# Dense rows and the gathering stage in one block: row numbers first, clears on GpSimd, the output weight's split behind the dense rows, values two heads at a time

## The chip, the cores and the metric

The program runs on one core of one Trainium2 chip. A core has five engines with instruction streams of their own: TensorE (PE; PEld is its weight load), VectorE (DVE), ScalarE (ACT), GpSimd (POOL) and SyncE (SP), which issues transfers. ScalarE and GpSimd issue transfers too. Transfers are cut into packets that run on 16 DMA engines. The engines meet through semaphores only. The metric is the device time of one execution in microseconds.

## The reference

One layer of graph attention with 16 heads of 64 columns over N = 4096 nodes of D = 1024 features, then a residual and a layer norm:

```
seq = (x @ W_seq).reshape(N, 16, 64)
score1, score2 = seq . a1, seq . a2                 # per head and node
scores = leaky_relu(score1[:, i] + score2[:, j], 0.2) + (1 - adj) * -65500
attn = softmax(scores, over j)
hidden = (attn @ seq).reshape(N, D) @ W_out + b_out
out = layernorm(x + elu(hidden))
```

`adj` is 0/1 with about 8 ones in a row, so nearly all rows can be computed from a short list of neighbours.

## The kernel before

Three blocks follow one another; between two blocks all engines meet.

*Block 1* (`project_search_sort`, to about 429 us) computes the projection, finds up to 24 neighbours of each row and ranks the rows by their number of neighbours. It writes the projected rows with 16 scores behind each (1040 numbers) to `seq_scratch` and a record of 64 numbers per row, neighbour indices among them, to `record_scratch`. It also loads W_out into `stage`. Few rows cannot be handled by lists; they come last in the ranking, in units of 16, and the number of units is in `ctrl`.

*Block 2* (`hard_rows`) computes these dense rows, one unit per turn of a loop. Here it turns once. VectorE and ScalarE first split W_out into a high and a low float16 half (L893, L790), 8 pieces each. Then VectorE clears `unit_weight` (L791), computes which pieces of the adjacency to fetch (`piece_at`, L800), GpSimd fetches them (`uadj`, L775), TensorE turns them (L868). For each of 8 pairs of heads VectorE makes the weights of 16 rows against all 4096 nodes: two products (L829), a maximum (L835), the product with the adjacency (L838), a sum (L842); TensorE multiplies them with the values in 32 matmuls (L880); ScalarE copies the result out (L902). SyncE loads the values in four transfers of 4 MB, four heads each, into two buffers (L761): a run of 1024 B per node. At the end VectorE divides (`uout`, L850) and GpSimd stores the 16 rows into `seq_scratch` (L780).

*Block 3* (`gather_and_finish`) handles 32 tiles of 128 rows. The tiles have 4 neighbours per row at first, then more, 11 to 14 and 18 towards the end, and a last tile with 4; 271 slots in all. For each slot GpSimd gathers 128 rows of `seq_scratch` into one of 26 ring slots of `near` (L1067), in a fixed order. For a tile VectorE computes the scores, once all its slots have landed (L1123 to L1131), ScalarE the exponent (L1286), VectorE the softmax weights and the product of each slot with them (L1151; some pairs of slots are added, L1157). TensorE turns and sums the slots in PSUM (L1229, 8 matmuls a turn); a turn frees the ring slot for the gather 26 places on. ScalarE splits the sum, TensorE multiplies it with W_out two tiles later (L1260), interleaved with the turns. GpSimd adds x through a transfer (L1073), VectorE and GpSimd do the norm, GpSimd stores (L1087). At the block's start SyncE loads the records (L1046), and ScalarE clears the 26 ring slots (L1281): 3, then 7, the first exponent, then 16.

Of the kernel before, what the change touches and what calls it, by code (L numbers as in the profile page):

```python
# [6 lines left out]
ALU = mybir.AluOpType  # L7
ACT = mybir.ActivationFunctionType
# [16 lines left out]
RING = 26  # L25
# [22 lines left out]
def gat_layer(nc, x, adj, w_seq, a1, a2, w_out, b_out, out):  # L48
# [9 lines left out]
    with outer:  # L58
        def keep(name, shape, dt):
            return outer.enter_context(nc.sbuf_tensor(name, shape, dt))  # L60

        identf = keep("identf", [P, P], F32)
        ones = keep("ones", [P, P], F32)
        powers = keep("powers", [P, NT, 2, HEADS], F32)
        max_s2 = keep("max_s2", [P, HEADS], F32)
        ctrl = keep("ctrl", [1, 2], I32)
        stage = keep("stage", [P, KT, D], F32)

        project_search_sort(nc, x, adj, w_seq, a1, a2, w_out, seq_d, rec_d, stage, identf, ones, powers, max_s2, ctrl,
                            N, D, NT, KT, ROW)  # L70
        w_hi = keep("w_out_hi", [P, KT, D], F16)
        w_lo = keep("w_out_lo", [P, KT, D], F16)
        hard_rows(nc, adj, seq_d, rec_d, stage, w_hi, w_lo, identf, ones, powers, max_s2, ctrl, N, D, NT, KT, ROW)
        gather_and_finish(nc, x, stage, w_hi, w_lo, b_out, seq_d, rec_d, out, identf, N, D, NT, KT, ROW)
# [592 lines left out]
def hard_rows(nc, adj, seq_d, rec_d, stage, w_hi, w_lo, identf, ones, powers, max_s2, ctrl, N, D, NT, KT, ROW):  # L667


    DH = D // HEADS  # L670
    QUAD = 4
    PAIRS = HEADS // 2
    PIECES = P // UNIT
    PT = NT // PIECES
    QUAD_P = 32
    LOADS = HEADS // QUAD
    with ExitStack() as ctx:
        def sb(name, shape, dt):
            return ctx.enter_context(nc.sbuf_tensor(name, shape, dt))

        def ps(name, shape, dt):
            return ctx.enter_context(nc.psum_tensor(name, shape, dt))

        def sem(name):
            return ctx.enter_context(nc.semaphore(name))

        urec = sb("urec", [UNIT, R_ALL], F32)
        piece_i = sb("piece_i", [P, 2], I32)
        piece = sb("piece", [P, 1], F32)
        of_row = sb("of_row", [P, 2], F32)  # L690
        piece_at = sb("piece_at", [P, 1], U32)
        row_at = sb("row_at", [UNIT, 1], U32)
        uadj = sb("uadj", [P, PT * P], F32)
        uadjT = sb("uadjT", [P, NT, UNIT], F32)
        bound = sb("ubound", [UNIT, HEADS], F32)
        expo = sb("uexpo", [UNIT, 2, HEADS], F32)
        scale = sb("uscale", [UNIT, 2, HEADS], F32)
        diag = sb("diag", [UNIT, 2, HEADS, UNIT], F32)
        factor = sb("factor", [P, 2, HEADS, UNIT], F32)
        values = sb("values", [P, 2, NT, QUAD * DH], F32)  # L700
        pos = sb("pos_w", [P, NT, 2, UNIT], F32)
        neg = sb("neg_w", [P, NT, 2, UNIT], F32)
        weight = sb("unit_weight", [P, 2, NT, 2, QUAD_P], F32)
        part_sum = sb("part_sum", [P, HEADS, UNIT], F32)
        recip = sb("urecip", [UNIT, HEADS], F32)
        uhid = sb("uhid", [UNIT, D], F32)
        uout = sb("uout", [UNIT, ROW], F32)
        adjT_ps = ps("uadjT_ps", [P, PT, UNIT, PIECES], F32)
        factor_ps = ps("factor_ps", [P, 2, HEADS * UNIT], F32)
        pair_ps = ps("pair_ps", [2 * QUAD_P, 2, 512], F32)  # L710
        total_ps = ps("total_ps", [UNIT, HEADS], F32)

        urec_in = sem("urec_in")
        of_row_in = sem("of_row_in")
        piece_made = sem("piece_made")
        piece_ready = sem("piece_ready")
        w_high = sem("w_out_high")
        weight_clear = sem("weight_clear")
        uadj_in = sem("uadj_in")
        expo_ready = sem("uexpo_ready")  # L720
        scale_ready = sem("uscale_ready")
        diag_ready = sem("diag_ready")
        lone_fixed = sem("lone_fixed")
        spread = sem("spread")
        turned = sem("turned")
        copied = sem("copied")
        values_in = [sem("values_in0"), sem("values_in1")]
        part_ready = sem("part_ready")
        weight_ready = sem("uweight_ready")
        sum_ready = sem("sum_ready")  # L730
        pair_done = sem("pair_done")
        pair_copied = sem("pair_copied")
        totalled = sem("totalled")
        recip_ready = sem("urecip_ready")
        unit_ready = sem("unit_ready")
        unit_out = sem("unit_out")
        carried = sem("carried_u")

        block = ctx.enter_context(nc.Block())
        seq_v = seq_d[0:N, :].rearrange("(t p) c -> p t c", p=P)  # L740
        adj_pieces = adj.rearrange("n (q c) -> (n q) c", q=PIECES)

        def number(eng):
            return eng.value_load(ctrl[0:1, 0:1], min_val=1, max_val=N // UNIT)

        def first_row(d):
            return d * -UNIT + (N - UNIT)

        @block.sync
        def _(sp):  # L750
            count = number(sp)
            with sp.Fori(0, count) as d:

                sp.dma_start(of_row[:, :], rec_d[bass.ds(first_row(d), UNIT), R_SELF:R_SELF + 2].rearrange("i (o c) -> i o c", o=1
                             ).broadcast_to([UNIT, PIECES, 2])).then_inc(of_row_in, 16)
                sp.dma_start(urec[:, :], rec_d[bass.ds(first_row(d), UNIT), :]).then_inc(urec_in, 16)
                for q in range(LOADS):
                    if q >= 2:
                        sp.wait_ge(pair_done, d * PAIRS + (2 * (q - 1) + 2))
                        sp.sem_inc(carried, 1)  # L760
                    sp.dma_start(values[:, q % 2, :, :], seq_v[:, :, q * QUAD * DH:(q + 1) * QUAD * DH]  # L761
                                 ).then_inc(values_in[q % 2], 16)
                sp.wait_ge(unit_out, (d + 1) * 16)
                sp.sem_inc(carried, 1)

        @block.gpsimd
        def _(pool):
            count = number(pool)
            pool.iota(piece_i[:, :], pattern=[[0, 2]], base=0, channel_multiplier=1).then_inc(piece_made, 1)
            pool.sem_inc(pair_done, 2)  # L770
            pool.sem_inc(pair_copied, 2)
            with pool.Fori(0, count) as d:
                pool.wait_ge(piece_ready, d + 1)
                pool.sem_inc(carried, 1)
                pool.indirect_dma_start(uadj[:, :], None, adj_pieces,  # L775
                                        bass.IndirectOffsetOnAxis(ap=piece_at[:, 0:1], axis=0),
                                        bounds_check=N * PIECES - 1).then_inc(uadj_in, 16)
                pool.wait_ge(unit_ready, d + 1)
                pool.sem_inc(carried, 1)
                pool.indirect_dma_start(seq_d, bass.IndirectOffsetOnAxis(ap=row_at[:, 0:1], axis=0),  # L780
                                        uout[:, :], None, bounds_check=2 * N - 1).then_inc(unit_out, 16)
                pool.wait_ge(unit_out, (d + 1) * 16)
                pool.sem_inc(carried, 1)

        @block.vector
        def _(dve):
            count = number(dve)
            for k in range(KT):
                dve.wait_ge(w_high, k + 1)
                dve.scalar_tensor_tensor(w_lo[:, k, :], stage[:, k, :], W_LIFT, w_hi[:, k, :], ALU.mult, ALU.subtract)  # L790
            dve.memset(weight[:, :, :, :, :], 0.0).then_inc(weight_clear, 1)  # L791
            dve.memset(uout[:, D:ROW], 0.0).then_inc(weight_clear, 1)
            dve.wait_ge(piece_made, 1)
            dve.tensor_scalar(piece_i[:, 1:2], piece_i[:, 0:1], PIECES - 1, None, ALU.bitwise_and)
            dve.drain()
            dve.tensor_copy(piece[:, :], piece_i[:, 1:2])
            dve.drain()
            with dve.Fori(0, count) as d:
                dve.wait_ge(of_row_in, (d + 1) * 16)
                dve.scalar_tensor_tensor(piece_at[:, :], of_row[:, 0:1].bitcast(U32), float(PIECES), piece[:, :],  # L800
                                         ALU.mult, ALU.add).then_inc(piece_ready, 1)
# [567 lines left out]
```

## Time and profile before

| what | value |
|---|---|
| median of 3 runs | 1182.71 us (1182.6 to 1183.75) |
| profiled execution | 1180.98 us, span 1179.1 us |
| busy: PE, DVE, POOL, ACT | 1018.8, 892.1, 771.9, 409.8 us |
| dense rows, 8 x 32 matmuls (two passes each) | 465.5 to 526.1 us |
| gathering stage, first scores to the end | 551.7 to 1179.1 us |

A row of a timeline gives the start, the length, the engine, the line and operation, what is written from what, and a count of instructions merged into it; in brackets stands how long the engine stood idle ahead of it and what ended that. Times count from the span's start.

### The profile page before, as it was taken

To read this page: it belongs to the slowest core of one execution; us is meant where nothing else is said; L and a number is where in the kernel's file an instruction comes from. 1 tells how busy PE (TensorE), PEld (TensorE's weight loads), DVE (VectorE), ACT (ScalarE), POOL (GpSimd) and SP (SyncE) were. 2 spreads that over 40 slices of the span, in tenths; PEclk is the share of its full clock that TensorE was granted. 3 is DMA by queue.
4 is the path that set the end of the run, shared out by engine and by line. 5 is a ranking of instruction groups with operands and counts; after the bars stand their busy time and mean duration, and the time that the engine had idled before them with its cause. 6 is when DMAs were issued, how large, how long until landed. Compare 5 with 4: busy or idle time off the path is not lost. (4 is left out here: it accounts for less than half of the span.)

```text
span 1179.1 us, 16916 instructions
## 1 busy us (share of the span) xinstructions
PE 1018.8 (86%) x6544; PEld 675.1 (57%) x6544; DVE 892.1 (76%) x1310; ACT 409.8 (35%) x482; POOL 771.9 (65%) x507
## 2 busy tenths in 40 slices
PE   4999998999997903980699999999999999998980
PEld 2466665666664602980455555666666666676630
DVE  6967757777769227953778999999999999996711
ACT  5155645655652130006422333332332222211231
POOL 7829969999990640005745687777788887884114
PEclk9999999999998955995699999999999999999995
DMA  8448996988899927537977999999999999995114
GB/s 351 150 167 312 360 425 257 356 320 325 326 328 312 313 79 251 182 103 223 380 231 207 266 290 296 306 305 316 325 308 333 303 365 330 356 338 139 37 36 142
DMA packets 100897, 316.89 MB, mean 269 GB/s; under 512 B 11063, under 2 KB 44855, under 8 KB 96724
## 3 DMA queue, kind: packets, MB, share of 16 engines
q0 software_dynamic: 49376, 171.59, 44.9%
q1 hardware_dynamic: 41652, 110.45, 27.6%
q10 hardware_dynamic: 9792, 33.82, 7.4%
q8 instruction: 49, 0.80, 0.3%
q14 instruction: 28, 0.23, 0.1%
HBM read 271.52 MB, written 51.97 MB: 274 GB/s over the span
## 5 line engine op out<-in xcount | busy, mean ns | idle before, releaser
L1067 POOL DMA_INDIRECT near<-seq_scratch,rec x271 | 294.7, 1087 | 121.2 <-issue 68.2
L1151 DVE TENSOR_TENSOR near<-near,weight_ps 128x1024 f32<-128x1024 f32 x271 | 317.5, 1215 | 1.1
L253 POOL TENSOR_TENSOR adj_in<-adj_in,number 128x4096 f32<-128x4096 f32 x32 | 283.1, 8923 | 31.0 <-DMA adj_in<-in_adj_dram 31.0
L1229 PE MATMUL accT<-identf,near 128*128 128x128 f32 x1760 | 234.3, 278 | 45.5 <-DVE near L1151 45.5
L1229 PEld LDWEIGHTS accT<-identf,near 128*128 128x128 f32 x1760 | 211.1, 144 | 88.7 <-DVE near L1151 47.3
L529 PE MATMUL seq_ps<-w_hi,xT_hi 128*128 128x352 f16 (+1 forms) x736 | 229.9, 321 | 8.3 <-DVE w_lo L329 7.9
L529 PE MATMUL seq_ps<-w_lo,xT_hi 128*128 128x352 f16 (+1 forms) x736 | 229.8, 321 | 0.0
L1260 PE MATMUL z_ps<-w_out_hi,hT_hi 128*128 128x512 f16 x512 | 194.7, 380 | 0.0
L1260 PE MATMUL z_ps<-w_out_lo,hT_hi 128*128 128x512 f16 x512 | 194.0, 379 | 0.0
L356 DVE MAX8 cand<-adj_in 128x8 f32<-128x1024 f32 x128 | 147.3, 1213 | 22.8 <-POOL adj_in L253 22.5
L532 PE MATMUL seq_ps<-w_hi,xT_lo 128*128 128x352 f16 (+1 forms) x736 | 156.9, 320 | 0.0
L601 ACT ACTIVATE unused<-adj_in 128x4096 bf16<-128x4096 f32 x32 | 115.8, 3619 | 63.6 <-POOL adj_in L253 63.4
L1260 PE MATMUL z_ps<-w_out_hi,hT_lo 128*128 128x512 f16 x512 | 127.6, 381 | 0.0
L529 PEld LDWEIGHTS seq_ps<-w_hi,xT_hi 128*128 128x128 f16 x736 | 72.5, 98 | 51.9 <-DVE w_lo L329 10.8
L1293 ACT ACTIVATE hT_hi<-accT 128x1024 f16<-128x1024 f32 x32 | 32.8, 1024 | 185.9 <-PE accT L1229 185.9
L532 PEld LDWEIGHTS seq_ps<-w_hi,xT_lo 128*128 128x128 f16 x736 | 72.4, 98 | 42.9 <-issue 0.5
L529 PEld LDWEIGHTS seq_ps<-w_lo,xT_hi 128*128 128x128 f16 x736 | 72.5, 98 | 40.6 <-issue 0.3
L1087 POOL DMA_INDIRECT out_dram<-stage,rec x32 | 46.1, 1442 | 65.0 <-ACT stage L1313 57.1
L337 DVE TENSOR_TENSOR xT_lo<-xT_ps,xT_hi 128x1024 f16<-128x1024 f32 x32 | 39.2, 1224 | 63.5 <-ACT xT_hi L595 63.1
L1260 PEld LDWEIGHTS z_ps<-w_out_hi,hT_hi 128*128 128x128 f16 x512 | 50.0, 98 | 56.3 <-issue 14.5
L1260 PEld LDWEIGHTS z_ps<-w_out_hi,hT_lo 128*128 128x128 f16 x512 | 50.3, 98 | 51.0 <-issue 0.6
L1260 PEld LDWEIGHTS z_ps<-w_out_lo,hT_hi 128*128 128x128 f16 x512 | 50.2, 98 | 42.4
(188 smaller groups left out, 1123.3 us busy)
## 6 DMA issues: line engine op xcount, KB each, us to landing
adj_in<-in_adj_dram SPq DMA_DIRECT2D x32, 2048.0 KB, 9.2
seq_scratch<-blank SPq DMA_DIRECT2D x32, 520.0 KB, 12.4
xin<-in_x_dram ACTq DMA_DIRECT2D x32, 512.0 KB, 9.7
values<-seq_scratch SPq DMA_DIRECT2D x4, 4096.0 KB, 15.0
seq_scratch<-seq ACTq DMA_DIRECT2D x28, 520.0 KB, 8.8
near<-seq_scratch,rec POOLq DMA_INDIRECT x271, 6.4
stage<-in_L_gnn_W_seq_dram SPq DMA_DIRECT2D x8, 512.0 KB, 10.7
stage<-in_L_gnn_W_out_dram SPq DMA_DIRECT2D x1, 4096.0 KB, 25.7
```

What stands on the lines that cost most here:

```text
L253: pool.tensor_tensor(adj_in[:, t % ADJS, :], adj_in[:, t % ADJS, :], number[:, :], ALU.mult).then_inc(is_numbered, 1)
L337: dve.tensor_tensor(xT_lo[:, buf, :, :].rearrange("p (b k) i -> p b k i", b=2), xT_ps[:, :, :, :], xT_hi[:, buf, :, :].rearrange("p (b k) ...
L356: mx = dve.max(cand[:, 0, 8 * q:8 * (q + 1)], adj_in[:, t % ADJS, q * QN:(q + 1) * QN])
L529: pe.matmul(seq_ps[:, par, c, 0:width], xT_hi[:, buf, k, :], part[:, k, c * width:(c + 1) * width], start=(k == 0 and part is w_hi), stop= ...
L532: mm = pe.matmul(seq_ps[:, par, c, 0:width], xT_lo[:, buf, k, :], w_hi[:, k, c * width:(c + 1) * width], start=False, stop=(k == KT - 1))
L601: act.activation(unused[:, :], adj_in[:, t % ADJS, :], ACT.Sign, accum_out=degree[:, t:t + 1]).then_inc(summed, 1)
L1067: pool.indirect_dma_start(near[:, n % RING, :], None, seq_d, bass.IndirectOffsetOnAxis(ap=rec[:, TILES[i], s:s + 1].bitcast(U32), axis=0), ...
L1087: pool.indirect_dma_start(out, own_rows(i), y[:, i % STAGE, :], None, bounds_check=N - 1).then_inc(out_stored[i % STAGE], 16)
L1151: dve.tensor_tensor(rows, rows, weight[:, i % 2, s, :].rearrange("p (h o) -> p h o", o=1).broadcast_to([P, HEADS, DH]), ALU.mult).then_inc ...
L1229: mm = pe.matmul(accT[:, par, c, :], near[:, ring(i, u[0]), c * P:(c + 1) * P], identf[:, :], start=(j == 0 and c % 4 == 0), stop=(j == le ...
L1260: mm = pe.matmul(z_ps[:, c, :], rows[:, par, k, :], part[:, k, c * 512:(c + 1) * 512], start=False, stop=(j == PER - 1))
L1293: act.activation(hT_hi[:, par, :, :], accT[:, par, :, :], ACT.Copy, scale=H_LIFT).then_inc(hT_high, 1)
```

## The change

Blocks 2 and 3 become one. The dense rows' buffers now lie in the first 20 ring slots of `near` and in `accT` and `z_ps`. VectorE computes the row numbers first; the low halves of W_out follow behind the dense rows. GpSimd makes the clears. ScalarE loads the records and the bias at the start, makes two high halves ahead of the dense rows and six behind, and clears 4 ring slots. The values come in eight transfers of 2 MB, two heads each (512 B per node), into three buffers. The ring has 24 slots. The loop over pairs is written out, and the three products of the first pair stand ahead of the wait for the adjacency.

```diff
-RING = 26
+RING = 24
...
+    LOADS = 3
+    UNCLEARED = 20
...
+        spare = near[:, 0:UNCLEARED, :].rearrange("p r c -> p (r c)")
+        sizes = [LOADS * NT * 2 * DH, 2 * NT * 2 * QUAD_P, NT * 2 * UNIT, NT * 2 * UNIT, 2 * HEADS * UNIT, N // PIECES,
+                 NT * UNIT, HEADS * UNIT]
...
+                for g in range(PAIRS):
+                    if g >= LOADS:
+                        sp.wait_ge(pair_done, u * PAIRS + (g - LOADS + 1))
+                        sp.sem_inc(carried, 1)
+                    sp.dma_start(values[:, g % LOADS, :, :], seq_v[:, :, g * 2 * DH:(g + 1) * 2 * DH]
+                                 ).then_inc(values_in[g % LOADS], 16)
...
+            pool.memset(uout[:, D:ROW], 0.0)
+            pool.memset(unit_weight[:, :, :, :, :], 0.0).then_inc(unit_clear, 1)
+            pool.memset(rest, 0.0).then_inc(unit_clear, 1)
...
-                if n < RING:
-                    pool.wait_ge(ring_clear, n + 1)
-                else:
+                if UNCLEARED <= n < RING:
+                    pool.wait_ge(ring_clear, n - UNCLEARED + 1)
+                if n >= RING:
                     pool.wait_ge(unit_turned, TURNED_AT[n - RING])
...
+            def w_low(first, last):
+                for k in range(first, last):
+                    dve.wait_ge(w_high, k + 1)
+                    dve.scalar_tensor_tensor(w_lo[:, k, :], stage[:, k, :], W_LIFT, w_hi[:, k, :],
+                                             ALU.mult, ALU.subtract).then_inc(w_split, 1)
...
+                unit_parts(u, 0)
+                dve.wait_ge(uadj_in, (u + 1) * 16)
...
+            w_low(0, KT)
             dve.wait_ge(const_made, 5)
...
+            act.dma_start(rec[:, :, :], rec_d.rearrange("(t p) r -> p t r", p=P)).then_inc(rec_in, 16)
+            act.dma_start(b_in[:, :], b_out.partition_broadcast(2)).then_inc(bias_in, 16)
+            for k in range(2):
+                act.activation(w_hi[:, k, :], stage[:, k, :], ACT.Copy, scale=W_LIFT).then_inc(w_high, 1)
...
-            for r in range(3, 10):
+            act.wait_ge(const_made, 5)
+            for k in range(2, KT):
+                act.activation(w_hi[:, k, :], stage[:, k, :], ACT.Copy, scale=W_LIFT).then_inc(w_high, 1)
+            for r in range(UNCLEARED, RING):
                 clear(r)
             exponent(0)
-            for r in range(10, RING):
-                clear(r)
```

VectorE at the start of the dense rows, before:

```order
324 L744 ISA x2
325 L790 SCALAR_TENSOR_TENSOR w_out_lo<-stage,w_out_hi 128x1024 x8
326 L791 MEMSET unit_weight 128x4096
327 L792 MEMSET uout 16x16
328 L794 TENSOR_SCALAR piece_i<-piece_i 128x1
329 L796 CAST piece<-piece_i 128x1
330 L798 UNCONDITIONAL_BRANCH
331 L798 ISA
332 L800 SCALAR_TENSOR_TENSOR piece_at<-of_row,piece 128x1
```

And now; `near` here is the part of the ring that holds the dense rows' buffers, and `accT` holds the factors:

```order
324 L875 ISA x2
325 L1062 TENSOR_SCALAR piece_i<-piece_i 128x1
326 L1064 CAST piece<-piece_i 128x1
327 L1066 UNCONDITIONAL_BRANCH
328 L1066 ISA
329 L1068 SCALAR_TENSOR_TENSOR piece_at<-of_row,piece 128x1
335 L1083 COPY near<-accT 128x512
337 L1046 TENSOR_TENSOR near<-near,powers 128x1024 x2
339 L1052 TENSOR_TENSOR near<-near 128x1024
340 L1088 TENSOR_SCALAR near<-near,of_row 128x512
```

The eight low halves and the clear have left the place ahead of `piece_at`, and three products stand ahead of L1088, the first instruction that needs the adjacency.

ScalarE behind the dense rows, before, from the first clears to the second exponent (L1286):

```order
220 L1281 ACTIVATE near<-zero 128x1040 x3
221 L1320 ACTIVATE b_high<-b_two 2x1024
222 L1281 ACTIVATE near<-zero 128x1040 x7
223 L1286 ACTIVATE weight_ps<-score 128x64
224 L1281 ACTIVATE near<-zero 128x1040 x16
225 L1286 ACTIVATE weight_ps<-score 128x80
226 L1293 ACTIVATE hT_hi<-accT 128x1024
```

And now, where L1256 is the exponent and L1251 the clear:

```order
223 L1300 ACTIVATE b_high<-b_two 2x1024
224 L1303 ACTIVATE w_out_hi<-stage 128x1024 x6
225 L1251 ACTIVATE near<-zero 128x1040 x4
226 L1256 ACTIVATE weight_ps<-score 128x64
227 L1256 ACTIVATE weight_ps<-score 128x80
228 L1263 ACTIVATE hT_hi<-accT 128x1024
```

Of 26 clears 4 are left, all ahead of the first exponent, and six high halves of W_out stand ahead of them.

## Rows read from the trace of the kernel before

**Rows 1.** The timeline of all engines around the dense rows, 420 to 520 us.

```profile
435.61 0.66 SPq L754 DMA_DIRECT2D of_row<-record_scratch  x1
...
436.37 9.17 DVE L790 SCALAR_TENSOR_TENSOR w_out_lo<-stage,w_out_hi 128x1024 f16<-128x1024 f32 x8 [18.62 <-ACT w_out_hi L893]
...
436.98 59.65 SPq L761 DMA_DIRECT2D values<-seq_scratch  x4
...
450.37 0.16 DVE L800 SCALAR_TENSOR_TENSOR piece_at<-of_row,piece 128x1 uint32<-128x1 uint32 x1 [0.26 <-issue]
...
451.51 1.14 POOL L775 DMA_INDIRECT uadj<-in_adj_dram,piece_at  x1 [16.04 <-DVE piece_at L800]
...
457.68 0.49 DVE L815 TENSOR_SCALAR uadj<-uadj,of_row 128x512 f32<-128x512 f32 x1 [5.66 <-DMA uadj<-in_adj_dram,piece_at]
...
459.44 0.69 DVE L819 COPY uadjT<-uadjT_ps 128x512 f32<-128x512 f32 x1 [0.67 <-PE uadjT_ps L868]
460.58 1.23 DVE L829 TENSOR_TENSOR pos_w<-factor,powers 128x1024 f32 x1 [0.44 <-DVE uadjT L819]
...
464.23 1.22 DVE L838 TENSOR_TENSOR unit_weight<-pos_w,uadjT 128x1024 f32<-128x1024 f32 x1
...
465.51 30.65 PE L880 MATMUL pair_ps<-values,unit_weight 128*64 128x128 f32 x256 [6.10 <-DVE unit_weight L838]
...
475.33 0.42 ACT L902 COPY uhid<-pair_ps 16x64 f32 x2 [24.09 <-PE pair_ps L880]
...
498.08 22.13 PE L880 MATMUL pair_ps<-values,unit_weight 128*64 128x128 f32 x201 [1.92 <-DMA values<-seq_scratch]
```

**Rows 2.** DMA queues, 437 to 461 us: packets, MB, share of 16 engines.

```profile
q1 hardware_dynamic: 7610, 7.60, 100.1%
```

**Rows 3.** DMA queues, 533 to 541 us, while the records are loaded.

```profile
q1 hardware_dynamic: 1044, 1.06, 56.7%
```

**Rows 4.** DMA issues of the whole run: count, KB, median us to landing.

```profile
of_row<-record_scratch SPq DMA_DIRECT2D x1, 1.0 KB, 2.0
...
uadj<-in_adj_dram,piece_at POOLq DMA_INDIRECT x1, 6.1
seq_scratch<-uout,row_at POOLq DMA_INDIRECT x1, 2.6
```

**Rows 5.** GpSimd's groups by form: busy us, mean ns.

```profile
L242 POOL IOTA number<- 128x4096 int32 x1 | 3.5, 3539 | 0.0
```

**Rows 6.** The timeline of all engines, 515 to 600 us.

```profile
526.35 0.42 ACT L902 COPY uhid<-pair_ps 16x64 f32 x2 [6.58 <-PE pair_ps L880]
...
527.45 1.21 DVE L850 TENSOR_TENSOR uout<-uhid,urecip 16x1024 f32<-16x1024 f32 x1
529.60 0.90 POOL L780 DMA_INDIRECT seq_scratch<-uout,row_at  x1 [76.95 <-DVE uout L850]
...
545.60 0.99 POOL L1067 DMA_INDIRECT near<-seq_scratch,rec  x1 [0.30 <-issue]
...
551.67 0.23 DVE L1123 TENSOR_TENSOR score<-near,offset 128x64 f32<-128x64 f32 x1 [8.57 <-DMA near<-seq_scratch,rec]
...
568.49 0.24 DVE L1140 TENSOR_REDUCE row_sum<-weight_ps 128x16 f32<-128x80 f32 x1 [5.68 <-ACT weight_ps L1286]
```

**Rows 7.** The timelines of DVE, GpSimd and PE, near 1029 us.

```profile
1028.76 1.22 DVE L1162 SCALAR_TENSOR_TENSOR stage<-stage 128x1024 f32<-128x1024 f32 x1
...
1028.87 1.96 POOL L1067 DMA_INDIRECT near<-seq_scratch,rec  x1 [0.30 <-issue]
...
1030.33 1.04 PE L1229 MATMUL accT<-identf,near 128*128 128x128 f32 x8
```

**Rows 8.** The timeline of VectorE, 1025 to 1105 us: its waits for gathers.

```profile
1039.26 0.39 DVE L1123 TENSOR_TENSOR score<-near,offset 128x224 f32<-128x224 f32 x1 [1.50 <-DMA near<-seq_scratch,rec]
...
1071.47 0.53 DVE L1123 TENSOR_TENSOR score<-near,offset 128x176 f32<-128x176 f32 x2 [9.29 <-DMA near<-seq_scratch,rec]
```

**Rows 9.** Busy us and (instructions) of PE, PEld, DVE, ACT, POOL; clock, DMA.

```profile
620.00:700.00 80.00, 80.00 (x452) 46.10 (x450) 71.74 (x108) 26.33 (x41) 53.50 (x50) 1.00 0.85 253
```

More of the change, by code:

```diff
@@ L926, in units, with gather_and_finish @@
     return order
-def gather_and_finish(nc, x, stage, w_hi, w_lo, b_out, seq_d, rec_d, out, identf, N, D, NT, KT, ROW):
+def gather_and_finish(nc, x, adj, stage, w_hi, w_lo, b_out, seq_d, rec_d, out, identf, ones, powers, max_s2, ctrl,
+                      N, D, NT, KT, ROW):
     DH = D // HEADS
@@ L946, in gather_and_finish @@
     TURNED_AT = {BASE[i] + s: FIRST_UNIT[i] + j + 1 for i in range(NT) for j, u in enumerate(UNITS[i]) for s in u}
-    PAIRS = [(i, u) for i in range(NT) for u in UNITS[i] if len(u) == 2]
+    SUMMED = [(i, u) for i in range(NT) for u in UNITS[i] if len(u) == 2]
     def scores_at(i):
@@ L1006, in gather_and_finish @@
         minus = sb("minus", [P, P], F16)
+        urec = sb("urec", [UNIT, R_ALL], F32)
+        piece_i = sb("piece_i", [P, 2], I32)
+        piece = sb("piece", [P, 1], F32)
+        of_row = sb("of_row", [P, 2], F32)
+        piece_at = sb("piece_at", [P, 1], U32)
+        row_at = sb("row_at", [UNIT, 1], U32)
+        bound = sb("ubound", [UNIT, HEADS], F32)
+        expo = sb("uexpo", [UNIT, 2, HEADS], F32)
+        scale = sb("uscale", [UNIT, 2, HEADS], F32)
+        recip = sb("urecip", [UNIT, HEADS], F32)
+        diag = sb("udiag", [UNIT, 2, HEADS, UNIT], F32)
+        uout = sb("uout", [UNIT, ROW], F32)
+        uhid = uout[:, 0:D]
+        spare = near[:, 0:UNCLEARED, :].rearrange("p r c -> p (r c)")
+        sizes = [LOADS * NT * 2 * DH, 2 * NT * 2 * QUAD_P, NT * 2 * UNIT, NT * 2 * UNIT, 2 * HEADS * UNIT, N // PIECES,
+                 NT * UNIT, HEADS * UNIT]
+        starts = [sum(sizes[:i]) for i in range(len(sizes) + 1)]
+        assert starts[-1] <= UNCLEARED * ROW
+        rest = spare[:, starts[-1]:UNCLEARED * ROW]
+        values, unit_weight, pos_w, neg_w, factor, uadj, uadjT, part_sum = (
+            spare[:, u:v] for u, v in zip(starts, starts[1:]))
+        values = values.rearrange("p (b t c) -> p b t c", b=LOADS, t=NT)
+        unit_weight = unit_weight.rearrange("p (b t h i) -> p b t h i", b=2, h=2, i=QUAD_P)
+        pos_w = pos_w.rearrange("p (t h i) -> p t h i", h=2, i=UNIT)
+        neg_w = neg_w.rearrange("p (t h i) -> p t h i", h=2, i=UNIT)
+        factor = factor.rearrange("p (s h i) -> p s h i", s=2, h=HEADS)
+        uadjT = uadjT.rearrange("p (t i) -> p t i", t=NT)
+        part_sum = part_sum.rearrange("p (h i) -> p h i", h=HEADS)
         weight_ps = ps("weight_ps", [P, 2, 512], F32)
@@ L1011, in gather_and_finish @@
         z_ps = ps("z_ps", [P, CH, 512], F32)
+        adjT_ps = accT[:, 0, 0:PT, :].rearrange("p c (i q) -> p c i q", q=PIECES)
+        factor_ps = accT[:, 0, PT:KT, :].rearrange("p (s c) i -> p s (c i)", s=2)
+        pair_ps = [z_ps[0:2 * QUAD_P, b, 0:2 * DH] for b in range(2)]
+        total_ps = accT[0:UNIT, 1, 0, 0:HEADS]
+        urec_in = sem("urec_in")
+        of_row_in = sem("of_row_in")
+        piece_made = sem("piece_made")
+        piece_ready = sem("piece_ready")
+        w_high = sem("w_out_high")
+        w_split = sem("w_out_split")
+        unit_clear = sem("unit_clear")
+        uadj_in = sem("uadj_in")
+        expo_ready = sem("uexpo_ready")
+        scale_ready = sem("uscale_ready")
+        diag_ready = sem("diag_ready")
+        lone_fixed = sem("lone_fixed")
+        spread = sem("spread")
+        turned = sem("turned")
+        copied = sem("copied")
+        values_in = [sem(f"values_in{b}") for b in range(LOADS)]
+        part_ready = sem("part_ready")
+        uweight_ready = sem("uweight_ready")
+        sum_ready = sem("sum_ready")
+        pair_done = sem("pair_done")
+        pair_copied = sem("pair_copied")
+        totalled = sem("totalled")
+        unit_ready = sem("unit_ready")
+        unit_out = sem("unit_out")
+        carried = sem("carried_u")
         rec_in = sem("rec_in")
@@ L1056, in _ @@
             pool.wait_ge(const_made, 5)
+            with pool.Fori(0, count) as u:
+                pool.wait_ge(piece_ready, u + 1)
+                pool.sem_inc(carried, 1)
+                pool.indirect_dma_start(uadj[:, :], None, adj_pieces,
+                                        bass.IndirectOffsetOnAxis(ap=piece_at[:, 0:1], axis=0),
+                                        bounds_check=N * PIECES - 1).then_inc(uadj_in, 16)
+                pool.wait_ge(unit_ready, u + 1)
+                pool.sem_inc(carried, 1)
+                pool.indirect_dma_start(seq_d, bass.IndirectOffsetOnAxis(ap=row_at[:, 0:1], axis=0),
+                                        uout[:, :], None, bounds_check=2 * N - 1).then_inc(unit_out, 16)
+                pool.wait_ge(unit_out, (u + 1) * 16)
+                pool.sem_inc(carried, 1)
             def own_rows(i):
```

357 lines of the change are left out of this document (127 added, 230 removed).

## The prediction

> **What bounds the kernel now.** I read three views: the timeline of the stretch around the dense rows, the DMA view, and the waits of the gathering stage. The reader is to see two different regimes.
>
> The dense rows run from 435 to 528.7 us, the end of uout [rows 1, 6]. They have a head, a body and a tail. In the head VectorE first makes the low halves of the output weight (8 pieces from 436.37) and a clear, and only at 450.37 the row numbers; the adjacency rows are asked for at 451.51 and used at 457.68; the first product waits until 465.51 [rows 1]. The body is eight pairs of heads. The first takes 475.33 - 465.51 = 9.8 us; the other seven reach 526.35, where one wait of 1.92 us for values is inside, so (526.35 - 475.33 - 1.92) / 7 = 7.0 us each [rows 1, 6]. VectorE needs about the same per pair, so neither hides much behind the other. The tail is the way from uout's end to the first gathered scores: 551.67 - 528.66 = 23.0 us [rows 6], in which the result is stored, one block ends, the next begins, the records are loaded and four gathers come in.
>
> The gathering stage has no single bound. From 620 to 700 us TensorE has no pause in 80 us and VectorE is busy for 71.7 [rows 9]; near the end VectorE waits for gathers, 1.50 us at 1039.26 and 9.29 us at 1071.47 [rows 8], while GpSimd issues one gather after the other.
>
> **The change part by part.** Durations are those of the profiled execution, 1180.98 us (span 1179.1); the median of the runs is 1182.71, so 1.7 us are added at the end.
>
> *Head.* The 8 low halves and the clear leave VectorE's path; the clear goes to GpSimd, which the trace shows only in small sizes; writing 4096 columns with another operation cost it 3.5 us [rows 5], and I take that, so GpSimd is ready at about 435.6 + 3.5 + 1.5 (my allowance for the small clears and constants) = 440.6. It may be 2 us either way, and either is covered only if VectorE's other work is longer. The row numbers need of_row, issued at 435.61 and landing 2.0 us later [rows 1, 4], so VectorE asks by 438.5 and GpSimd issues at about 440.8 instead of 451.51. Landing after 6.1 us [rows 4]: 446.9. Meanwhile the factors and the three products of pair 0 (460.58 to 464.23, 3.65 us [rows 1]) are done ahead of that wait, by about 448.0. Then the fix of the rows, the turn and the copy, 460.13 - 457.68 = 2.45 us with the copy's end, and the weight of 1.22 us: first product at about 452.0. Gain 13.5 us.
>
> *Body.* The 1.92 us wait may go, since loads are half as large and three deep. 452.0 + 9.8 + 7 x 7.0 = 510.8, and uout 2.3 us after that (528.66 - 526.35): 513.1 instead of 528.66, a gain of 15.5. What can be late instead is the load. Each piece is now 512 B, not 1024. While only such loads ran, 7610 packets of 1 KB took 100.1% of 16 engines for 24 us, 50.5 ns each [rows 2]; the record load, whose pieces are 256 B, took 56.7% of 8 us for 1044 packets of 1 KB, 69.5 ns, or 17.4 ns per piece [rows 3]. A piece of 512 B lies between: at best half of 50.5, 25.3; at worst two of 17.4, 34.8; on the line between the two rows 28.4. Each engine has 4096 / 16 = 256 pieces per load: 6.5, 8.9 or 7.3 us. I take 7.3. The eighth load lands at 437.0 + 2.0 (as of_row) + 4.5 (the record load, now beside it: 1044 x 69.5 ns / 16) + 0.8 (the adjacency rows) + 8 x 7.3 = 502.7, and the last pair wants it at 452.0 + 9.8 + 6 x 7.0 = 503.8. So it is just hidden. At 8.9 us it lands at 515.5, 11.7 too late.
> The Trainium skill, page DMA: Bandwidth & Descriptors, section Specifications, puts the smallest transfer at line rate at 512 B. By that rule the load would cost 6.5 us and the sum would stay as it is; no row here has 512 B, so nothing yet agrees or disagrees.
>
> *Tail.* Row records are loaded at the start, no block ends, and the first 20 ring slots need no clear. After uout GpSimd starts its store 0.94 us later, it lands after 2.6 [rows 4, 6], and 0.7 us allowed for the loop's end gives the first gather at +4.2; the fourth starts 3 x 1.30 us later, +8.1. In the trace the fourth is issued at 545.60 and used at 551.67, 6.07 us [rows 6]: scores at +14.2 instead of +23.0, 8.8 us less.
> VectorE spends that time on the eight low halves, 9.2 us [rows 1], so the last ends at +9.2 and 5.0 us are left for the small constants that follow. ScalarE's six high halves and four clears begin ahead of uout. All this lies under the gathers' landing; were it to come out, VectorE's work would cost only what passes +14.2.
> But it is not free for GpSimd. A gather's issue of 0.99 us became 1.96 when it began at 1028.87 inside a VectorE operation with two operands in SBUF, which ended at 1029.98; the gather ended 0.85 us after that [rows 7]. The low halves are eight such operations back to back, exactly where the first gathers are issued. At the best each gather slips in between: no loss. At the worst the first waits for the last, ending at +10.1 rather than +5.2: 4.9 us. I take 3, two to three gathers held by one operation each: gain 5.8 us.
> The Trainium skill, page SBUF — State Buffer, section SBUF: two separate sides, says that VectorE and GpSimd share a port pair that whoever starts first holds for its whole instruction, a two-input VectorE operation among them, and it speaks against putting this work beside GpSimd's gathers. The row agrees for a single operation; who wins between operations in a row it does not show, and by the rule's letter the loss could be anywhere up to the 4.9.
>
> *Clears.* ScalarE cleared 16 slots between the first two exponents, and VectorE stood 5.68 us for the second at 568.49 [rows 6]. With 4 clears before the first exponent that wait goes. What is late next is TensorE, which from there on has no pause [rows 9], so the gain counts as far as TensorE's stream starts earlier. Bounds 0 and 5.7; I take 5.0, as its first output product follows the second tile's last turn.
>
> *Ring of 24.* A gather may go out when the slot 24 back, not 26, is turned. The gather at 1028.87 is number 246 of the order; the slot 24 back from it is turned by the eight matmuls of 1030.33, which end at 1031.37 [rows 7]. So it could go out 2.5 us later at the earliest. GpSimd has no pause there beyond the 0.30 us between issues [rows 7], so the last gather for the wait at 1039.26 is 2.5 us late too, and the wait at 1071.47 can grow by as much again [rows 8]. Bounds 0 (lateness eaten by gathers that land faster) and 5.0; I take 4. Earlier tiles' gathers land well before use, and there it costs nothing.
>
> *Sum.* 15.5 + 5.8 + 5.0 - 4.0 = 22.3 us. 1180.98 - 22.3 = 1158.7, and with 1.7 for the median 1160.4.
>
> **Rivals.**
> *A. Loads bound the dense rows.* Pieces of 512 B at 34.8 ns. For it: the sum above leaves only 1.1 us to spare. Against: the line between the rows. 1160.4 + 11.7 = 1172.1 at the most.
> *B. TensorE and the ring swallow the front gain.* The clears' 5.0 is not passed on, the ring costs 5.0 and the gathers are held for 4.9: 5.0 + 1.0 + 1.9 = 7.9 us more, 1168.3. For it: TensorE without a pause [rows 9]. Against: its stream begins behind those very turns.
> *C. A and B together:* 1160.4 + 11.7 + 7.9 = 1180.0, at the edge of no change.
> *D. Slower: each piece costs a packet whatever its size,* 50.5 ns. Place: the values' loads. A load is 12.9 us, the last lands at 547.5, uout ends at 556.8 instead of 513.1: 1204. It decides against the change from 10.2 us per load, 40 ns per piece, on. Against: 256 B pieces at 17.4 ns [rows 3].
> *E. Nothing is held and the ring is deep enough:* 3 + 4 + 0.7 us better, 1152.7.
>
> **How the numbers follow.** Forecast 0.57, A 0.13, B 0.12, C 0.03, D 0.04, E 0.11. The likeliest one's own range is 1153 to 1168. From 1150 to 1174 holds all but C, D and the outer ends. 0.2% or 2.4 us is about what a measurement tells from no change. Forecast, A, B and E are faster: 0.93. Within: 0.02 of C. Slower: D and the rest of C, 0.05.
>
> **What would show it.** In the changed profile: the adjacency request near 441 and the first product near 452 (head); pairs 7.0 us apart without waits for values, the last copy near 511 (body), and packets of values near 57 ns per KB; first scores about 17 us after uout, with the first gathers' issues longer than 1 us beside the low halves (tail); no wait for the second exponent (clears); waits for gathers of 3 to 4 us and about 11 us before the last two large tiles' scores (ring). The prediction is wrong if TensorE waits for values in most pairs, if scores come 20 us or later after uout, or if VectorE waits for gathers before the largest tiles as well.

## The result, and the profile after

| | before | after |
|---|---|---|
| time, median (range) | 1182.6 us (1179.2 to 1183.75), 5 runs | 1172.9 us (1169.59 to 1174.08), 5 runs |
| ratio, 95% interval | | 0.9917 [0.9896, 0.9937] |
| the profiled execution | 1180.98 us, span 1179.1 | 1174.08 us, span 1172.3 |

The kernel became 9.7 us faster; 22.3 us were forecast. The direction was right and the size was not: less than half of it came.

The two traces are best compared from the issue of of_row on, the first transfer of the dense rows. It stands at 435.61 us before [rows 1] and at 436.67 us after, and in the other traces of this study anywhere from 432.00 to 436.70. The block ahead of it is the same code in all of them, so that this spread is none of the change's. From of_row to the end of the span it took 1179.1 - 435.61 = 743.5 us before and 1172.3 - 436.67 = 735.6 after: 7.9 us less. Cut at four marks:

| stretch | before | after | gain | forecast |
|---|---|---|---|---|
| of_row's issue to uout's end (head and body) | 93.05 | 81.09 | 12.0 | 15.5 |
| to the first scores (tail) | 23.0 | 22.5 | 0.5 | 5.8 |
| to the first product with the output weight (clears) | 29.0 | 24.3 | 4.7 | 5.0 |
| to the end (ring of 24) | 598.5 | 607.7 | -9.3 | -4.0 |
| sum | 743.5 | 735.6 | 7.9 | 22.3 |

Each row has its lines below.

**Head.** The timeline of the changed kernel, start in us, length, engine and line, what it works on, and in brackets the idle time ahead with what ended it:

```profile
436.41 0.90 ACTq L1286 DMA_DIRECT2D rec<-record_scratch  x1
436.67 0.64 SPq L884 DMA_DIRECT2D of_row<-record_scratch  x1
...
442.68 0.16 DVE L1068 SCALAR_TENSOR_TENSOR piece_at<-of_row,piece 128x1 uint32<-128x1 uint32 x1 [5.70 <-DMA of_row<-record_scratch]
443.82 1.10 POOL L912 DMA_INDIRECT near<-in_adj_dram,piece_at  x1 [2.93 <-DVE piece_at L1068]
...
456.65 0.69 PE L1225 MATMUL z_ps<-near 128*64 128x128 f32 x2 [2.23 <-DVE near L1101]
```

VectorE stands for of_row until 442.68, 6.0 us after its issue instead of the 2.0 of [rows 4]. ScalarE's load of all records went out 0.26 us ahead of it, and in the DMA view of 438 to 442.6 us its queue (q10) takes nearly all of the 16 engines (packets, MB, share of 16 engines):

```profile
q10 hardware_dynamic: 986, 1.00, 101.6%
```

GpSimd's clears are not what it waits for: GpSimd itself stands 2.93 us for the piece numbers. The first product comes at 456.65, not near 452.

**Body.** The DMA view of 470 to 500 us, while only values are loaded (packets, MB, share of 16 engines):

```profile
q1 hardware_dynamic: 17035, 8.69, 119.9%
```

This is 16 x 30 / 17035 = 28.2 ns a piece of 512 B, at 290 GB/s; the line between two rows had given 28.4 (a share over 100% says that packets overlap on an engine, so the rate is taken from the count). Pairs of heads follow 7.0 us apart and no product waits for values; the loads' traffic ends near 505 us and the last pair starts at 508.4, where 502.7 and 503.8 had been forecast.

**Tail.** The timeline again:

```profile
516.55 1.21 DVE L1113 TENSOR_TENSOR uout<-uout,urecip 16x1024 f32<-16x1024 f32 x1
517.69 9.15 DVE L1057 SCALAR_TENSOR_TENSOR w_out_lo<-stage,w_out_hi 128x1024 f16<-128x1024 f32 x8
518.70 9.06 POOL L917 DMA_INDIRECT seq_scratch<-uout,row_at  x1 [73.78 <-DVE uout L1113]
...
530.46 1.04 POOL L931 DMA_INDIRECT near<-seq_scratch,rec  x1 [2.71 <-issue]
...
540.29 0.22 DVE L987 TENSOR_TENSOR score<-near,offset 128x64 f32<-128x64 f32 x1 [10.58 <-DMA near<-seq_scratch,rec]
```

The row to look at is GpSimd's store of uout: its issue takes 9.06 us where it took 0.90 [rows 6]. It begins 1.0 us into VectorE's eight low halves and ends 0.92 us after the last of them. All gathers stand behind it, and VectorE then waits 10.58 us for the first.

**Clears.** VectorE no longer stands for the second exponent (5.68 us in [rows 6]): its sum at 551.90 has no wait. The last line is the first product with the output weight; in the kernel before it stands at 580.65 (PE L1254).

```profile
541.51 0.23 ACT L1256 ACTIVATE weight_ps<-score 128x64 f32<-128x64 f32 x1 [15.28 <-DVE score L995]
547.34 0.24 ACT L1256 ACTIVATE weight_ps<-score 128x80 f32<-128x80 f32 x1 [5.60 <-DVE score L995]
551.90 0.23 DVE L1004 TENSOR_REDUCE row_sum<-weight_ps 128x16 f32<-128x80 f32 x1
...
564.57 0.38 PE L1192 MATMUL z_ps<-b_pair,lift 2*128 2x512 f16 x1
```

**Ring of 24.** From its first product with the output weight on TensorE has no pause for 437.6 us in either kernel, with the same number of matmuls. The columns of this view are those of [rows 9]; the first row is the kernel before, the second the changed one:

```profile
580.65:1018.29 437.64, 437.64 (x2616) 272.18 (x2615) 411.24 (x588) 131.83 (x199) 326.45 (x302) 1.00 0.93 302
564.57:1002.20 437.63, 437.63 (x2616) 272.11 (x2616) 408.42 (x579) 131.06 (x197) 330.70 (x300) 1.00 0.94 303
```

So what is gained ahead of the first product comes whole to the late tiles, and the 9.3 us are lost behind that stretch. VectorE's waits for gathers between 995 and 1075 us in the changed kernel:

```profile
1005.76 0.38 DVE L987 TENSOR_TENSOR score<-near,offset 128x208 f32<-128x208 f32 x1 [2.78 <-DMA near<-seq_scratch,rec]
1032.77 0.46 DVE L987 TENSOR_TENSOR score<-near,offset 128x80 f32<-128x80 f32 x2 [5.38 <-DMA near<-seq_scratch,rec]
1062.77 0.53 DVE L987 TENSOR_TENSOR score<-near,offset 128x240 f32<-128x240 f32 x2 [6.88 <-DMA near<-seq_scratch,rec]
```

Three waits, 15.0 us, where before had two, 10.8 [rows 8], and the first is a tile that did not wait before. Over the run a gather's issue takes 1128 ns on average where it took 1087.

TensorE stands behind these waits, once before (first line) and twice after:

```profile
1074.97 1.97 PE L1229 MATMUL accT<-identf,near 128*128 128x128 f32 x8 [5.00 <-DVE near L1151]
1036.26 1.97 PE L1167 MATMUL accT<-identf,near 128*128 128x128 f32 x8 [4.40 <-DVE near L1015]
1066.27 1.97 PE L1167 MATMUL accT<-identf,near 128*128 128x128 f32 x8 [3.91 <-DVE near L1015]
```

Towards the end of each of these waits its granted clock falls to the lower of its two levels, 1.2 from 2.4 GHz, and TensorE goes on at that (0.50 in the column ahead of the last two; first row before, the others after):

```profile
1074.80:1078.20 3.40, 3.23 (x12) 2.34 (x13) 3.33 (x6) 2.34 (x4) 0.22 (x1) 0.50 0.02 5
1035.40:1042.20 6.80, 5.95 (x22) 4.34 (x23) 6.70 (x9) 2.72 (x4) 2.18 (x3) 0.50 0.97 359
1066.10:1069.50 3.40, 3.23 (x12) 2.35 (x13) 3.33 (x6) 2.34 (x4) 0.49 (x1) 0.50 0.10 35
```

The eight matmuls of a turn take 1.97 us there and 1.04 at the higher level [rows 7]. By estimate from these rows TensorE so loses half of its busy time in them, 1.6 us before and 4.6 after. With its waits, 5.0 and 8.3 us, that is 6.3 of the 9.3 us.

### The profile page after: what moved, and what is told of

Its sections match the earlier page's. It is cut to its first block and busy times, and to the rows that moved or that the text cites. A ratio compares the mean times of both kernels' runs of the same rounds, so it can differ in the third digit from the quotient of the medians.

```text
span 1172.3 us, 16837 instructions
## 1 busy us (share of the span) xinstructions
PE 1022.4 (87%) x6544; PEld 677.2 (58%) x6544; DVE 889.3 (76%) x1308; ACT 388.9 (33%) x461; POOL 785.5 (67%) x510
## 5 line engine op out<-in xcount | busy, mean ns | idle before, releaser
L931 POOL DMA_INDIRECT near<-seq_scratch,rec x271 | 305.8, 1128 | 120.9 <-issue 74.0
L1263 ACT ACTIVATE hT_hi<-accT 128x1024 f16<-128x1024 f32 x32 | 32.8, 1024 | 171.6 <-PE accT L1167 171.6
L951 POOL DMA_INDIRECT out_dram<-stage,rec x32 | 43.6, 1362 | 60.3 <-ACT stage L1283 52.0
```

The source lines that it names most:

```text
L931: pool.indirect_dma_start(near[:, n % RING, :], None, seq_d, bass.IndirectOffsetOnAxis(ap=rec[:, TILES[i], s:s + 1].bitcast(U32), axis=0), ...
L951: pool.indirect_dma_start(out, own_rows(i), y[:, i % STAGE, :], None, bounds_check=N - 1).then_inc(out_stored[i % STAGE], 16)
L1263: act.activation(hT_hi[:, par, :, :], accT[:, par, :, :], ACT.Copy, scale=H_LIFT).then_inc(hT_high, 1)
```

## The experiments

Ten kernels, in three groups of runs beside the kernel before, whose median was 1181.9, 1182.5 and 1182.1 us there. "From of_row" is the profiled execution's stretch from of_row's issue to the end of its span: 743.5 us before, 735.6 for the changed kernel.

### The store held by the low halves

**lows_from_psum.** The same eight operations in the same place, with the second operand in PSUM:

```
-  dve.scalar_tensor_tensor(w_lo[:, k, :], stage[:, k, :], W_LIFT, w_hi[:, k, :], ...
+  dve.scalar_tensor_tensor(w_lo[:, k, :], stage[:, k, :], W_LIFT, accT[:, 0, :, :] ...
```

> The changed kernel, but the eight low halves are made with the accumulator in PSUM as second operand in place of the high halves in SBUF: their values are not those of the reference, their number, length (1.15 us) and place are the same. Theory: GpSimd's store of the dense rows (9.06 us long in the changed kernel) is held by VectorE operations with two operands in SBUF, one behind the other. Then here the store's issue takes about 0.9 us, the first gather starts some 4.5 us after uout's end instead of 12.7, and the first scores come about 15 us after it instead of 22.5; the whole is about 7 us faster than the changed kernel. Rival: the store is slow for a reason of its own (its transfer, ScalarE's high halves beside it, the end of the loop); then it takes 9 us here too and nothing changes.

Its timeline:

```profile
515.79 9.12 DVE L1057 SCALAR_TENSOR_TENSOR w_out_lo<-stage,accT 128x1024 f16<-128x1024 f32 x8
516.80 0.90 POOL L917 DMA_INDIRECT seq_scratch<-uout,row_at  x1 [73.30 <-DVE uout L1113]
520.39 1.04 POOL L931 DMA_INDIRECT near<-seq_scratch,rec  x1 [2.70 <-issue]
...
530.35 0.22 DVE L987 TENSOR_TENSOR score<-near,offset 128x64 f32<-128x64 f32 x1 [2.72 <-DMA near<-seq_scratch,rec]
```

VectorE works as long (9.12 us), and the store's issue is back at 0.90. So it is not the length of VectorE's work, nor ScalarE's high halves, which run beside it here too, but the two operands in SBUF. (With its place the second operand changes its type, float16 to float32; VectorE's time stays the same.) One run of 1165.21 us; from of_row 728.1, 7.5 less than the changed kernel.

**lows_in_gap.** VectorE's low halves are moved ahead of the totals, where it stood 10.61 us in the changed kernel's trace (ScalarE's high halves go into the loop with them):

```
+                for k in range(2, KT):                      # ScalarE, behind the exponent in the loop
+                    act.activation(w_hi[:, k, :], ...
+                w_low(0, KT)                                # VectorE, ahead of the totals
-            w_low(0, KT)                                    # VectorE, behind uout
```

> The changed kernel, with the eight low halves moved to the 10.6 us in which VectorE waits for the last pair and the totals, and the last six high halves right behind the first exponent of the dense rows. Theory (the store and the first gathers are held by the low halves): the dense rows end as before the move (uout at 517.8 or up to 0.5 us later), the store's issue takes 0.9 us, first scores about 14.5 us after uout, 8 us earlier than in the changed kernel; of these 7 to 8 us arrive at the end, since GpSimd is what paces the late tiles: about 1165.5 us. Rival (TensorE sets the end of the gathering stage and had 16 us of gain already): the scores come 8 us earlier, but the end moves by less than 3 us.

```profile
504.24 9.16 DVE L1057 SCALAR_TENSOR_TENSOR w_out_lo<-stage,w_out_hi 128x1024 f16<-128x1024 f32 x8
...
514.77 1.21 DVE L1114 TENSOR_TENSOR uout<-uout,urecip 16x1024 f32<-16x1024 f32 x1
...
516.92 1.10 POOL L917 DMA_INDIRECT seq_scratch<-uout,row_at  x1 [73.34 <-DVE uout L1114]
520.72 1.04 POOL L931 DMA_INDIRECT near<-seq_scratch,rec  x1 [2.70 <-issue]
...
530.62 0.22 DVE L987 TENSOR_TENSOR score<-near,offset 128x64 f32<-128x64 f32 x1 [11.94 <-DMA near<-seq_scratch,rec]
```

1165.34 us (1159.88 to 1167.31), ratio to before 0.9854 [0.983, 0.9878]; 7.6 us faster than the changed kernel. Scores come 530.62 - 515.98 = 14.6 us after uout, where the prediction's sum without the hold had 14.2. VectorE waits 11.94 us there and it costs nothing, because that is the gathers' own way.

### The row numbers behind the record load

**records_later.** ScalarE's record load waits for the two small ones, and the bias load moves to SyncE behind the values:

```
+ sp.dma_start(b_in[:, :], b_out.partition_broadcast(2))     # behind the loop over values
...
- act.dma_start(rec[:, :, :], ...)                           # ahead of the first high halves
- act.dma_start(b_in[:, :], ...)
...
+ act.wait_ge(of_row_in, 16)                                 # behind them
+ act.wait_ge(urec_in, 16)
+ act.dma_start(rec[:, :, :], ...)
```

> The changed kernel with the dense stage's two small record loads left alone at the start: ScalarE issues the 128 tiles' record load only when both have landed, and the bias load moves to SyncE behind the last values. Theory (the first record load, of_row, waited behind the 128 tiles' record load on the 16 DMA engines: 6.0 us in the changed kernel against the 2.0 us that I had taken): of_row lands within 2.5 us, the gather of the adjacency pieces is issued 3.5 to 4 us earlier, the first product and the dense rows' end come 3 to 4 us earlier, and the kernel takes 1168.5 to 1170.5 us. Rival (the values' loads set the start of the products, so the record load's place is nothing): the first product within 1 us of where it was, the kernel within 1 us of the changed kernel, and the values land later for it.

```profile
432.62 0.65 SPq L884 DMA_DIRECT2D of_row<-record_scratch  x1
...
434.63 0.16 DVE L1069 SCALAR_TENSOR_TENSOR piece_at<-of_row,piece 128x1 uint32<-128x1 uint32 x1 [1.70 <-DMA of_row<-record_scratch]
...
435.65 0.87 ACTq L1291 DMA_DIRECT2D rec<-record_scratch  x1
...
437.97 1.10 POOL L913 DMA_INDIRECT near<-in_adj_dram,piece_at  x1 [1.13 <-issue]
...
449.82 0.47 PE L1226 MATMUL z_ps<-near 128*64 128x128 f32 x1 [2.23 <-DVE near L1102]
```

of_row lands 2.0 us after its issue, and the first product comes 17.2 us after it instead of 20.0: 2.8 us, less than the 3 to 4 expected, because GpSimd now is late with its own clears (its gather follows them with no wait but 1.13 us of issue). The bias load, which moved as well, is no rival: in the changed kernel's trace its 8 KB pass between 445.2 and 446.0 us, when of_row has landed. From of_row 731.8, 3.8 less. By the medians it is 1171.13 us (1166.16 to 1173.79), ratio 0.9906 [0.9885, 0.9927], which alone does not tell 1172.9 from 1169; the pair below does.

**gap_and_later.** Both repairs.

> The changed kernel with two repairs: the low halves of the output weight are taken into VectorE's wait ahead of the totals (the high halves into the loop), and the record load waits for the two small ones. Theory: the two gains add, 7.6 of the first and 3 to 4 of the second: 1161 to 1163 us. Rival (a gain at the front is lost again in the gathering stage, whose late tiles go by the ring of 24): less than 1.5 us over the first repair alone, 1164 us or more.

1160.66 us (1157.62 to 1162.08), ratio 0.9816 [0.9794, 0.9838]: 4.7 us below the first repair alone. From of_row 723.9, 4.2 less than it. The gains add, and a gain at the front is not lost in the gathering stage. That this is close to the 1160.4 forecast for the change is chance: against the kernel before the tail gains 8.1 us here where 5.8 were forecast, and the last stretch loses 9.3 where 4.0 were.

### The ring

**before_ring24.** The kernel before, with `RING = 24` for 26.

> The kernel before with 24 ring slots in place of 26 and nothing else. Theory (GpSimd issues without a pause from about tile 20 on, and the ring sets by how much it is ahead when that begins): two slots less cost two slots' time of the middle tiles, about 4.6 us, with 2 to 4 more in the last tiles: 1187 to 1191 us against 1182.6, with waits for gathers before the scores of the tiles with 13, 14 and 18 slots of some 3, 5 and 10 us. Rival (the late loss of the changed kernel comes from gathers' issues that happen to fall together with VectorE's two-operand operations): within 2 us of the kernel before.

1188.87 us (1184.44 to 1191.52), ratio 1.0065 [1.0045, 1.0085]: 7.0 us slower. From of_row 747.9, 4.4 more; and with two slots fewer to clear its second exponent comes 14.7 us after the first scores instead of 16.6, so the ring itself cost about 6.3 (7.5 from the first product on). Its waits for gathers, late in the run:

```profile
1015.10 0.38 DVE L1123 TENSOR_TENSOR score<-near,offset 128x208 f32<-128x208 f32 x1 [2.41 <-DMA near<-seq_scratch,rec]
1043.40 0.46 DVE L1123 TENSOR_TENSOR score<-near,offset 128x80 f32<-128x80 f32 x2 [6.69 <-DMA near<-seq_scratch,rec]
1073.79 0.53 DVE L1123 TENSOR_TENSOR score<-near,offset 128x240 f32<-128x240 f32 x2 [7.29 <-DMA near<-seq_scratch,rec]
```

The same three tiles as in the changed kernel, 16.4 us against 10.8 [rows 8]: the third wait is the ring's doing, and nothing else of the change is needed for it. TensorE stands twice here too, 3.86 us up to 1046.88 and 4.25 up to 1077.29, and goes on at a granted clock of 0.50 both times.

**after_ring22.** The changed kernel with `RING = 22`.

> The changed kernel with 22 ring slots in place of 24 and nothing else. Theory (ring): again about 4.6 us for two slots and 2 to 4 more in the last tiles, 1177.5 to 1182 us, while the first project of TensorE and its turns up to tile 20 stay where they are. Rival (collisions, not the ring): 1173 us within 2.

1183.59 us (1178.13 to 1186.62), ratio 1.0005 [0.9987, 1.0022]: 10.7 us slower than with 24, a little more than expected, and all of the change's gain is gone. Now six tiles wait, from 770 us on: 1.39, 3.78, 3.10, 5.36, 5.86 and 11.00 us, 30.5 in all. The second pair of slots costs more than the first.

**ring_26.** The changed kernel with 26 slots; the dense rows' small tiles move into the ring's last slots to make room:

```
-RING = 24
+RING = 26
-        uout = sb("uout", [UNIT, ROW], F32)
+        uout = spare[0:UNIT, at:at + ROW]
...
```

> The changed kernel with the gather ring back at 26 slots; to make room uout, the diagonal, and the dense rows' small tiles lie in the ring's last slots. Theory (with two slots fewer the late gathers are issued some 4 us later each, and it is this that the last tiles lose): 5 to 9 us faster than the changed kernel, 1164 to 1168 us, nothing of it before tile 20. Rival (GpSimd's own rate of issue and its collisions with VectorE pace the late tiles, the ring's depth no longer): within 2.5 us of the changed kernel, 1170.5 to 1173.

```profile
1024.71 0.39 DVE L987 TENSOR_TENSOR score<-near,offset 128x224 f32<-128x224 f32 x1 [2.33 <-DMA near<-seq_scratch,rec]
1054.61 0.59 DVE L987 TENSOR_TENSOR score<-near,offset 128x176 f32<-128x176 f32 x2 [6.97 <-DMA near<-seq_scratch,rec]
...
1058.18 1.97 PE L1168 MATMUL accT<-identf,near 128*128 128x128 f32 x8 [6.11 <-DVE near L1015]
```

1165.21 us (1163.82 to 1167.28), ratio 0.9852 [0.9828, 0.9876]; 7.7 us faster than the changed kernel, from of_row 729.6, 6.1 less. VectorE's waits fall from 15.0 to 9.3 us, which is most of it, and TensorE stands once, as before the change.

**all_three.** All repairs together.

> The changed kernel with all three repairs: low halves in the wait ahead of the totals, the record load behind the two small ones, the ring back at 26 slots. Theory: the gains add, 7.6 + 3.5 + 5 to 9 below 1172.9: 1152.5 to 1157 us, which is also about the time that I had forecast for nothing held. Rival (the late tiles are paced by GpSimd's issue, so that the ring's and the front's gains overlap): 1158 to 1163 us.

1157.63 us (1153.79 to 1158.19), ratio 0.9774 [0.975, 0.9798]: the fastest version, 25 us below the kernel before. The median lies between the two expectations. From of_row 719.8, 15.8 less than the changed kernel, of 7.5 + 3.8 + 6.1 = 17.4 that the three gave one by one. They add but for about 2 us.

### The clears put back

From the first gather on, the traces of the kernels with equal rings differed by about 2 us at most (637.9 us before and 635.9 in ring_26), although the clears' step had shown 4.7 at the first product. So I supposed that the gathering stage gives that step back, and tested it.

**idle_acts_24 and idle_acts_26.** Sixteen idle writes on ScalarE between the first two exponents, in the changed kernel and in ring_26:

```
+ for r in range(16):
...
+     act.activation(e[:, r % 2, :], zero[:, 0:1].broadcast_to([P, D]), ACT.Copy).then_inc(idle, 1)
...
```

> The changed kernel (ring of 24) with sixteen idle writes of 128x1024 put on ScalarE between the first and the second exponent, where the kernel before had sixteen clears of the ring (15.4 us): the delay that my step on the clears counted at 5.0 us is put back, and nothing else. Both theories expect the second exponent some 10 us later and the first product with the output weight 4.5 to 5 us later. Theory (from the first gather on the stage goes by GpSimd's chain of gathers and the ring, so that a delay of VectorE at the second tile is made up by the end): the kernel 0.5 to 2.5 us slower than the changed kernel, 1173.5 to 1175.5 us. Rival (the forecast's step: the 5.0 us stand to the end): 1177 to 1179 us.

> The same sixteen idle writes in the kernel with the ring of 26 slots, which took 1165.2 us. Theory (made up by the end): 0.5 to 2.5 us slower, 1165.7 to 1167.7 us. Rival (the 5.0 us stand to the end where the ring leaves more room): 1169.5 to 1171 us.

The trace of idle_acts_24:

```profile
539.14 15.22 ACT L1317 ACTIVATE stage<-zero 128x1024 f32<-128x1024 f32 x16
...
554.66 0.24 DVE L1005 TENSOR_REDUCE row_sum<-weight_ps 128x16 f32<-128x80 f32 x1 [4.81 <-ACT weight_ps L1257]
...
566.35 0.38 PE L1193 MATMUL z_ps<-b_pair,lift 2*128 2x512 f16 x1
```

The first product comes 566.35 - 537.75 = 28.6 us after the first scores, against 24.3 without the writes: 4.3 us. In idle_acts_26 it comes 571.08 - 541.56 = 29.5 us after them, against 23.5 in ring_26: 6.0 us. The medians are 1177.43 us (ratio 0.9956 [0.9939, 0.9974]), 4.5 above the changed kernel, and 1173.14 us (0.9921 [0.9901, 0.9941]), 7.9 above ring_26; from of_row 2.7 and 4.4 more. My supposition, that all but 0.5 to 2.5 us is made up, falls; the forecast's step stands in the main. By the traces a part is given back: from the first product to the end these kernels take 606.6 and 599.3 us, 1.2 and 2.1 less than without the writes. The medians show none of that; 7.9 is more than the delay itself and above what either theory expected.

## Why the prediction was wrong, step by step

**Head and body: right in kind, 3.5 us short.** The order of events was as told. of_row was priced at 2.0 us from a trace in which it was alone; I counted the record load's 4.5 us against the values and not against the small load beside it, with which it started. records_later gives 2.0 again, and 2.8 us of the 3.5 in the first product. The values' term came out right, 28.2 ns a piece for 28.4, and rivals A and D fall: no product waits. That the median lies near A's 1172.1 is chance. A little luck is in the 28.4 too, for the 50.5 ns of [rows 2] include the start of the loads. From 439 to 450 us, when they run full, the kernel before shows

```profile
q1 hardware_dynamic: 3794, 3.89, 108.4%
```

that is 16 x 11 / 3794 = 46.4 ns a piece of 1 KB, 353 GB/s; the line from the 17.4 ns of [rows 3] to this has 27.1 at 512 B. The Trainium skill, page DMA: Bandwidth & Descriptors, section Specifications, has 512 B as the smallest size at line rate. The measurement disagrees and decides: 290 GB/s against 353.

**Tail: the step that failed.** "At the best each gather slips in between: no loss. At the worst the first waits for the last [...] I take 3." The row at 1028.87 [rows 7] showed one operation and one gather, and I spread the loss over two or three gathers held for one operation each. In fact GpSimd did not come in between any two of the eight, since the 0.92 us that its issue lasts beyond the last of them are all that it takes alone (0.90). And what stood there was not a gather but the store on which all gathers wait: begun at 518.70, it was held for 8.2 us beyond its 0.90, all of it on the path. The bound of 4.9 was too small as well, since it let the store pass first. lows_from_psum shows the mechanism and lows_in_gap the price, 7.5 and 7.6 us. The Trainium skill, page SBUF — State Buffer, section SBUF: two separate sides, has the lock by which a VectorE operation with two SBUF inputs keeps out a GpSimd operation that reads SBUF; the trace agrees on VectorE's side (what GpSimd's issue reads no run varies), and adds what the prediction had left open, that GpSimd did not win between operations that follow one another.

**Clears: right.** 4.7 us at the first product for 5.0, no wait for the second exponent, and 4.5 and 7.9 us lost again by the medians (2.7 and 4.4 by the traces) when the delay is put back. Rival B, that TensorE swallows it, falls.

**Ring: the mechanism was right, the size was not.** I asked only how much later the gathers of two known waits go out, 2.5 us each, and took 4. Measured: 7.0 us by the medians in the kernel before and 7.7 in the changed one, 6.1 to 7.5 by the traces. A third tile began to wait (2.78 us at 1005.76 after, 2.41 in before_ring24), which the prediction had named as a sign against it. And the sum went by VectorE's waits alone. It left out that TensorE then stands too, now twice, and works on at half of its clock, 4.6 us of loss by the estimate above for 1.6 before.

With 26 slots the stretch from the first product on is 601.4 us (from 562.10 in ring_26 to 1163.5), 2.9 more than before. TensorE's one wait there is 6.11 us for 5.00, and it is busy for 5.2 us at the lower clock behind it (1056.6 to 1063.4) for 3.2, by estimate 1.0 us more lost; the last 0.8 is not settled. In idle_acts_26, where the first product comes 6.0 us later after the first scores, the stretch is 599.3. Collisions do not explain the 2.9: of 271 gathers 73 meet a VectorE operation of 1024 columns with two SBUF operands in ring_26, and their issue takes 1.42 us on average (the other 198 take 1.01); in idle_acts_26 it is 75, at 1.40, and before 69, at 1.31.

**The sum.** 22.3 forecast; 3.5 lost in the head, 5.3 in the tail, 0.3 at the clears and 5.3 in the last stretch leave 7.9 by the traces, and 9.7 by the medians. Given back by repairs: 7.6 for the tail, 7.7 for the ring, and 4.7 for the head on top of the tail's.

## What to carry to other kernels

Work that is put into another engine's shadow must be asked for its operands' place, not only for its length: here a row of eight VectorE operations with two SBUF inputs stopped GpSimd's transfer for the whole row, and what is held may be the one transfer that everything follows. Look for a place where GpSimd has nothing to issue, or read one operand from PSUM. A duration taken for a small transfer holds for the company it had in that trace; ask what the change issues beside it. And when a buffer ring shrinks, count the tiles that nearly waited as well as those that did: two slots cost 7 us here, the next two 11. A gain ahead of an engine that then works without a pause, as TensorE here, reaches the point where that engine first stands; look there for what takes it back.

## What the runs showed of the hardware that was not expected

- GpSimd's issue of a transfer beside eight VectorE operations in a row with two SBUF operands: 9.06 us instead of 0.90; with one operand in PSUM 0.90.
- A load of 1 KB issued 0.26 us behind a 1 MB load on another queue landed after 6.0 us; without the large load ahead of it, 2.0.
- TensorE, after a wait of 4.4 us late in the run, went on at a granted clock of 0.50 (1.2 GHz): a turn of eight matmuls took 1.97 us instead of 1.04.
- Pieces of 512 B: 28.2 ns each on 16 engines, 290 GB/s, against 46.4 ns and 353 GB/s for 1024 B.
